# Attention on one core: the product of probabilities and values in two bursts of a group instead of four

**Profile.** The page is one execution under the profiler, slowest core; times in us unless marked ns, Lnnn a source line. Parts: engine busy times, 40 slices in busy tenths (PEclk is TensorE's granted clock), DMA queues, the critical chain, the costliest instruction groups (busy, mean ns, idle before and its releaser), DMA issues.

```text
span 620.5 us, 12357 instructions
## 1 busy us (share of the span) xinstructions
PE 559.8 (90%) x3285; PEld 260.4 (42%) x3286; DVE 434.0 (70%) x1005; ACT 413.5 (67%) x919; POOL 209.5 (34%) x356
## 2 busy tenths in 40 slices
PE   3598999999999999999989999999997769999980
PEld 1122333343343333334324433433334659887770
DVE  4689888888888888889778898887714624443341
ACT  2018778777867877786677677677793837776730
POOL 9203003033230603423151333305123165555552
PEclk8559999999999999999999999999998979999976
DMA  4702511610441261054117204609002511111100
GB/s 140 173 1 93 132 36 53 164 42 20 137 87 35 87 153 38 20 139 84 37 50 163 63 14 131 98 1 324 3 1 74 156 45 50 41 41 39 45 25 1
DMA packets 44168, 47.11 MB, mean 76 GB/s; under 512 B 11453, under 2 KB 35393, under 8 KB 44114
## 3 DMA queue, kind: packets, MB, share of 16 engines
q1 hardware_dynamic: 40210, 41.88, 26.2%
q0 software_dynamic: 2272, 4.24, 2.0%
q10 hardware_dynamic: 1632, 0.39, 0.3%
HBM read 30.28 MB, written 16.27 MB: 75 GB/s over the span
## 4 chain that ended last, share of the span: by engine, by line
PE 65%; DVE 10%; POOL 10%; issue 6%; DMA 3%; SPq 3%; ACT 1%; POOLq 0%; DVEq 0%
PE st_bank L548 19%; PE pv_bank L554 19%; PE s_bank L538 17%; POOL out_dram L1400 6%; DVE maxima L892 4%; POOL out_rstd L1411 3%; PE misc L502 2%; PE misc L567 2%; DVE probs L1218 2%; DVE out_stats L1224 1%; DMA q_stack<-shift_t 1%; DVE out_mean_var L1227 1%; POOL routed_rows L1306 1%; PE misc L586 1%; PE misc L522 1%
## 5 line engine op out<-in xcount | busy, mean ns | idle before, releaser
L892 DVE TENSOR_REDUCE maxima<-s_bank 128x1 f32<-128x512 f32 x512 | 329.5, 682 | 72.8 <-PE s_bank L538 67.6
L769 ACT ACTIVATE probs<-st_bank 128x512 f32<-128x512 f32 x512 | 282.5, 596 | 99.7 <-PE st_bank L548 89.9
L538 PE MATMUL s_bank<-k_stack,q_stack 96*128 96x512 bf16 x512 | 201.6, 396 | 13.9 <-DMA q_stack<-split_parts 10.1
L548 PE MATMUL st_bank<-q_stack,k_stack 128*128 128x512 bf16 x512 | 194.3, 384 | 3.6 <-ACT probs L769 2.3
L554 PE MATMUL pv_bank<-probs,v_stack 128*32 128x512 f32 x1024 | 135.7, 604 | 0.0
L548 PEld LDWEIGHTS st_bank<-q_stack,k_stack 128*128 128x128 bf16 x512 | 49.9, 99 | 145.0 <-ACT probs L769 75.1
L1341 POOL CAST shift<-maxima 128x16 bf16<-128x16 f32 x32 | 6.3, 196 | 229.0 <-DVE maxima L892 229.0
L538 PEld LDWEIGHTS s_bank<-k_stack,q_stack 96*128 96x128 bf16 x512 | 50.3, 99 | 68.8 <-DVE maxima L892 24.9
L864 ACT ACTIVATE probs<-s_bank,probs 128x128 f32<-128x128 f32 x156 | 44.6, 368 | 24.6 <-PE s_bank L697 17.6
L1400 POOL DMA_INDIRECT out_dram<-probs x39 | 40.4, 1035 | 52.9 <-DVE out_var L1229 46.7
L1218 DVE TENSOR_SCALAR probs<-probs,out_mean_var,out_rstd 128x128 f32<-128x128 f32 x39 | 13.5, 346 | 57.8 <-POOL out_rstd L1411 57.8
(11 more groups left out here) (134 smaller groups left out, 509.0 us busy)
## 6 DMA issues: line engine op xcount, KB each, us to landing
k_stack<-split_parts SPq DMA_DIRECT2D x96, 96.0 KB
q_stack<-split_parts SPq DMA_DIRECT2D x96, 96.0 KB
split_parts<-qk_parts SPq DMA_DIRECT2D x24, 256.0 KB, 2.1
routed_rows<-pad_rows SPq DMA_DIRECT2D x8, 325.0 KB
probs<-routed_rows SPq DMA_DIRECT2D x39, 65.0 KB, 1.8
xt_in<-in_x_t_dram SPq DMA_DIRECT2D x8, 256.0 KB, 2.8
x_in<-in_x_dram SPq DMA_DIRECT2D x8, 256.0 KB, 3.3
split_parts<-qk_parts SPq DMA_DIRECT2D x16, 128.0 KB, 2.0
```

The source lines that it names most:

```text
L538: nc.tensor.matmul(bank[:, :], q_stack[0:ROWS_S, par, h, i * P:(i + 1) * P], k_stack[0:ROWS_S, par, h, :], start=True, stop=True).then_inc ...
L548: nc.tensor.matmul(bank[:, :], k_stack[:, par, h, i * P:(i + 1) * P], q_stack[:, par, h, :], start=True, stop=True).then_inc(st_filled, 1)
L769: nc.scalar.activation(probs[:, n % 2, j, i, :], bank_of(st_bank, j, i)[0][:, :], ACT.Exp, scale=SCALE).then_inc(exp_done, 1)
L892: nc.vector.reduce_max(maxima[:, n % 2, j * TILES + i:j * TILES + i + 1], bank_of(s_bank, j, i)[0][:, :], AXIS_X).then_inc(s_reduced, 1)
```

**Old kernel.**

| | before |
|---|---|
| median of 3 runs | 623.0 us (622.15 to 623.54) |
| profiled execution | 622.22 us |
| its span | 620.5 us |
| TensorE busy | 559.8 us (90%) |
| VectorE busy | 434.0 us (70%) |
| ScalarE busy | 413.5 us (67%) |
| GpSimd busy | 209.5 us (34%) |
| mean granted TensorE clock | 0.946 |

**Reference program.**

```python
# x: (8, 512, 128) float32; 16 heads of 8 channels
qkv = einsum('bld,ed->ble', x, w_qkv) + b_qkv
q, k, v = split(qkv, 3)                      # each to (8, 512, 16, 8)
attn = softmax(einsum('blhc,bmhc->bhlm', q, k) / sqrt(128))
heads = einsum('bhlm,bmhc->blhc', attn, v)
x = layernorm(x + heads @ w_o.T + b_o + x)
# then 8 experts, the best one for each token: gelu(x @ w1[e] + b1[e]) @ w2[e] + b2[e]
x = layernorm(x + x + weight * y)
```

**Patch.**

`BURST = 2`: the product of a group stands behind the second and the fourth head, two key tiles each, where one key tile stood behind each of the four. The two waits ahead of it (all probabilities of group n-1, and the bank copied out) move with it, from the first head to the second.

```diff
         LOOPED = 3
+        BURST = 2
...
-                        if multiplying:
-                            if j == 0:
+                        if multiplying and (j + 1) % BURST == 0:
+                            if j == BURST - 1:
 
                                 pe.wait_ge(exp_done, (b * GROUPS + n) * GR)
                                 if behind(b, par, n, 2):
                                     pe.wait_ge(pv_copied, b * GROUPS + n - 1)
-                            probs_v(*multiplying, j, (n - 1) % 2)
+                            for i in range(j + 1 - BURST, j + 1):
+                                probs_v(*multiplying, i, (n - 1) % 2)
```

**Effect.** Run time went up by 3.8%.

The change makes the kernel slower: 646.39 us in the median (645.47 to 648.82) against 622.75 us, a ratio of 1.0385 (95% interval 1.0353 to 1.0417). The range on record ended at 625.0 us.

What follows compares the result with a forecast made beforehand. TensorE was taken to bound the attention, VectorE close behind. Of about 14 us of transitions saved, 6 to 7 us were taken as kept, less 1 to 2 in the last two groups: 618.0 us predicted, range 610.5 to 625.0.

Steps and rivals of the forecast that it cites:

- TensorE sets the pace of the attention before the change: Attention, 80 to 430 us: TensorE bounds the kernel, its shown waits about 2 us of 350, with VectorE close behind.
- Two products together save 0.23 us of way in and out: Product bursts in the attention: two together take 1.95 us instead of 2.18, saving 0.23 us twice in each of 31 groups.
- VectorE runs dry for 0.4 us and its start-up behind each pair: Behind each pair: a 2.40 us gap against three banks, 1.95 us of maxima, leaves VectorE dry up to 0.4 us plus start-up.
- the 14 us saved: All 31 attention groups: transitions removed by pairing save about 14 us if nothing else waits; most expected to be given back.
- three full banks: Score banks ahead of a pair: three maxima of about 0.65 us give VectorE 1.95 us of work while no scores are made.
- Groups in which VectorE has little else to do keep their 0.46 us: Groups with queries and keys, and the first batch, keep 0.46 us; those with statistics, routing and counts gain nothing or lose tenths.
- The way to a slower kernel: All groups: starved VectorE becomes the limit, each loses 0.1 us or more net, ending near 626 us; chance of slower 0.20.
- The last two groups: End of the attention, where ScalarE already holds up at the three transposed banks: a long burst costs perhaps 1 to 2 us.

**Why the prediction was wrong.**

**The main cause.** With the product in two lumps VectorE, which takes the row maxima of the scores, runs dry at each lump, then falls behind on the eight score tiles that come without a product between them, and TensorE is held until it has caught up. That it is VectorE's pace is shown: with each maximum cut from 0.68 to 0.42 us, and all matmuls and exponentials kept, two lumps took 616.65 us and four products 615.06 us, 1.6 us apart and with overlapping runs, where with full maxima it was 646.39 against 622.75 us, 23.6 us apart. The order of running dry and falling behind is read from the trace.

**TensorE sets the pace of the attention before the change: right.** It had about 2 us of shown waits in 350, and with the shorter maxima and four products two steady batches took 108.1 us, as against 107.7.

**Two products together save 0.23 us of way in and out: right.** From the score matmul ahead of a pair to the product are 0.31 us, from there to the next matmul 1.86 (264.32, 264.63 and 266.49 us in the trace). Less the 0.22 us that stand between any two score matmuls, a pair costs 1.95 us, as was worked out from the four products in a row at the end. The Trainium skill, "TensorEngine Tiling (Array Packing)", section Key Properties, says that changing the tiling mode drains TensorE; the trace fits that, with 0.86 us for one more product in the same mode and 1.09 for one that stands alone among score matmuls of full width, though no run here tells a drain from another cost of the way in and out.

**VectorE runs dry for 0.4 us and its start-up behind each pair: the right mechanism, but what it costs was far too small, and this step failed.** Of the 14 us saved the forecast let about 7 or 8 be given back, where about 38 were (14, and the 23.6 lost). The gap between the score matmuls on either side of a pair came out as forecast, 2.39 us, and from the second of them to the maximum another 0.42 us pass (266.71 to 267.13 us in the trace). Against this 2.81 us the forecast set three full banks, 1.95 us of work, with 0.65 us for a maximum that its own row gives as 0.68. Counted from the start of the last score matmul ahead of a pair, VectorE had 1.9 to 2.3 us of work left at six of the 16 pairs of the two batches, but only 1.3 to 1.6 at the other ten. So it stood idle for 0.55 to 1.52 us behind a pair, 1.14 in the mean; behind the small product that follows the pair at 264.63 us it was dry a second time, for 0.44 us. The banks were no fuller before the change, when TensorE waited for nothing in these batches: 1.3 to 1.7 us ahead of more than half of the 32 products.

The forecast also took it that VectorE makes this up wherever it has little else to do. An estimate from the two batches says that on the average of the groups it can't: VectorE's work is 11.4 us a group (91.3 us in eight), and its idle time behind two pairs 2.3 us, 13.7 us together before any other wait. With all transitions saved and nothing held TensorE would take 13.0 (107.7 less 3.7 us, in eight). A group took 14.3 us.

**Groups in which VectorE has little else to do keep their 0.46 us: wrong.** From the transposed shift of one group to that of the next it was 13.25 to 13.79 us over two batches before and 14.06 to 14.53 after; no group kept anything.

**What the prediction left out** is that a product between two heads had a use of its own: for 1.09 us TensorE asked VectorE for nothing, and VectorE could finish the head's maxima and empty the one bank that the small products share. Without it TensorE reaches that bank too early, with 20 us of waits there. That bank is where the loss shows, not what causes it: with the small product moved to just ahead of the pair those waits were gone and the kernel took 652.3 us, 23.3 us more than four products with the same move (629.0 us), the waits now at the score banks. With the bank emptied one maximum earlier in VectorE's order the kernel took 649.1 us. Nor is it that the two products touch: four single products, placed so that none lay between the two uses of that bank, with two and six score tiles between neighbours in turn, took 652.0 us.

**The way to a slower kernel was named, and mispriced.** The forecast's rival, that VectorE becomes the limit of all groups, is what happened, but 626 us were given for it, by 0.1 us or more a group. In the two batches, eight groups, it was 6.8 us: 0.85 us a group. In them 3.7 us of transitions were saved (16 times 0.23), so about 10.5 us of holding were added, of which 7.9 show as waits of TensorE for VectorE.

**The last two groups** lost what was forecast for them, 1 to 2 us, a figure that had no sum behind it: from the transposes in the first head of the last but one to the four products after the last, with eight products between in both kernels, it was 21.56 us before (446.55 to 468.11) and 23.50 after (470.98 to 494.48).

The Trainium skill, "Perfetto Trace Analysis", section Optimization Strategy, says that where the most contended engine changes over time, interleaving those stretches may help. The trace fits that, if a product, where VectorE runs dry, and a run of score tiles, where it falls behind, are taken as such stretches: in turns four times a group two batches took 107.7 us, twice a group 114.5.

What stays open is how the 0.85 us of a group divide between VectorE's dry time at a pair and the catching up that it lost between heads: every order tried changed both. Nor did the 3.7 us of transitions show once the maxima were short: two batches took 108.6 us with two lumps and 108.1 with four products, so some 4 us of holding were left. Of these, 2.5 us are waits of TensorE for VectorE's second step on the projections (`qk_rest`), ahead of which stands a copy by ScalarE; the rest is not explained.

**What to carry to other kernels.**

A block of work on the bounding engine that feeds nobody may be what lets its followers catch up; before such blocks are put together, ask what each follower does in the gap and in the longer run between gaps, with its banks as full as the trace shows them at that moment, and add its work and its idle time in the gaps up for a whole group. A follower that is idle for a seventh of the time can still become the limit once its work comes in lumps. If a wait moves to another place with the time unchanged when the order is altered, look at the engine that is waited for rather than at the place.

**What the runs showed of the hardware that was not expected.**

In the profiled execution of the changed kernel one stretch about half way ran at half clock. VectorE began its maxima 3.42 us late there, TensorE waited 1.38 us and soon after 1.05 us, and then the granted clock went from 1.00 to 0.50, the lower of the two levels (1.2 GHz), until about 336.7 us:

```profile
327.69 0.39 PE L539 MATMUL s_bank<-k_stack,q_stack 96*128 96x512 bf16 x1 [1.38 <-DVE maxima L894]
...
330.32 0.27 PE L528 MATMUL misc<-ident_bf,shift 128*48 128x128 bf16 x1 [1.05 <-DVE qk_rest L903]
...
332.34 3.64 PE L555 MATMUL pv_bank<-probs,v_stack 128*32 128x512 f32 x16
```
```profile
329.00:331.00 2.00, 0.95 (x4) 0.33 (x4) 2.00 (x4) 0.53 (x1) 0.76 (x1) 0.73 0.19 67
331.00:333.00 2.00, 2.00 (x8) 0.43 (x10) 1.51 (x3) 1.75 (x4) 0.63 (x1) 0.50 0.01 4
333.00:335.00 2.00, 2.00 (x16) 0.39 (x8) 0.14 (x1) 0.00 (x0) 1.92 (x3) 0.50 0.00 0
```

The pair took 3.64 us where the others take 1.92, and its batch (303.6 to 366.0 us) 62.4 us where its neighbours take 57.3. The kernel before has the same late start there (3.28 us) and a batch of 56.5 us beside 53.9, with the clock at 1.00 throughout, though TensorE waited 0.62, 1.30 and 0.28 us. The kernel with four single products, none of them between the two uses of `misc`, went to 0.50 there too, behind waits of 0.66, 1.16 and 1.05 us. With pairs and the small product moved behind its head (waits of 1.07 and 0.65 us), and with pairs and the bank emptied sooner (1.41 and 0.46 us), the clock stayed at 1.00; the batch of the last took 59.0 us beside 57.3. The rest of the loss, some 3.4 us in each batch at full clock, has nothing to do with the clock.
